# Cross-attention and mixture of experts on one core: key weights in three transfers, another order of heads and of context squares

**Profiler page.** How to read it: one execution, slowest core, us unless ns; L and a number is a source line. 1 busy time by engine, 2 the same in 40 slices (tenths; PEclk the granted TensorE clock), 3 DMA queues, 4 the chain that set the end, 5 groups by cost and what they waited for, 6 DMA issues and landing times.

```text
span 110.5 us, 1927 instructions
## 1 busy us (share of the span) xinstructions
PE 103.3 (93%) x659; PEld 82.3 (74%) x659; DVE 78.7 (71%) x162; ACT 71.3 (64%) x115; POOL 56.1 (51%) x102
## 2 busy tenths in 40 slices
PE   6999999998799999989969999998999999999990
PEld 6988777855468459439848998656689999999870
DVE  0267967747959859968994342583989998888871
ACT  5243775793379587856995618968488766777500
POOL 7823598888888898899489387302100000000000
PEclk9999999999999999999999999999999999999999
DMA  3999999699700983693000000000299200000002
GB/s 90 250 292 269 411 415 389 191 393 392 276 9 0 298 296 154 180 419 153 0 0 0 6 0 0 0 0 12 85 341 384 109 0 0 0 0 0 0 6 83
DMA packets 4573, 16.31 MB, mean 148 GB/s; under 512 B 605, under 2 KB 1515, under 8 KB 4307
## 3 DMA queue, kind: packets, MB, share of 16 engines
q1 hardware_dynamic: 4419, 15.95, 40.9%
q10 hardware_dynamic: 144, 0.23, 0.7%
HBM read 15.93 MB, written 0.25 MB: 146 GB/s over the span
## 4 chain that ended last, share of the span: by engine, by line
PE 65%; DVE 17%; ACT 9%; issue 5%; ACTq 0%; DVEq 0%
PE ring L878 6%; PE ring L880 6%; PE ring L879 6%; PE ring L745 5%; PE misc_ps L616 4%; PE score_ps L700 4%; ACT square_junk L994 4%; PE score_ps L896 4%; PE attn_ps L769 4%; PE ring L671 3%; PE score_ps L908 3%; PE score_ps L912 3%; PE score_ps L909 3%; DVE probs L1257 3%; PE ring L672 3%
## 5 line engine op out<-in xcount | busy, mean ns | idle before, releaser
L1128 ACT ACTIVATE keyproj<-ring 128x896 f32<-128x896 f32 x16 | 14.7, 920 | 8.6 <-PE ring L880 8.5
L769 PEld LDWEIGHTS attn_ps<-wkq_space,mixT 128*112 128x112 f32 x128 | 14.2, 177 | 2.6 <-issue 2.6
L769 PE MATMUL attn_ps<-wkq_space,mixT 128*112 128x128 f32 x128 | 15.2, 276 | 0.1
L878 PE MATMUL ring<-hT_hi,w_hi 128*128 128x448 f32 (+2 forms) x36 | 14.1, 392 | 0.2
L879 PE MATMUL ring<-hT_lo,w_hi 128*128 128x448 f32 (+2 forms) x36 | 12.6, 349 | 0.0
L880 PE MATMUL ring<-hT_hi,w_lo 128*128 128x448 f32 (+2 forms) x36 | 12.6, 349 | 0.0
L538 POOL TENSOR_TENSOR w_lo<-w_full,w_hi 128x256 fp32r<-128x256 f32 x16 | 11.7, 730 | 1.3
L1476 DVE TENSOR_TENSOR keyproj<-keyproj,ctx_space 128x896 f32<-128x896 f32 x11 | 11.9, 1085 | 0.0
L994 ACT ACTIVATE square_junk<-ctx_space 128x1500 bf16<-128x1500 f32 x8 | 11.6, 1448 | 0.3
L986 ACT ACTIVATE mixT<-ring 128x448 f32<-128x448 f32 x15 | 7.1, 549 | 4.8 <-PE ring L745 4.7
L1236 DVE TENSOR_REDUCE row_max<-score_ps 128x8 f32<-128x448 f32 x8 | 5.0, 621 | 5.8 <-PE score_ps L700 5.8
(11 more groups left out here) (191 smaller groups left out, 253.1 us busy)
## 6 DMA issues: line engine op xcount, KB each, us to landing
ctx_space<-in_ctx_dram SPq DMA_DIRECT2D x4, 1500.0 KB, 6.6
ctx_space<-gates_dram SPq DMA_DIRECT2D x1, 1568.0 KB, 8.8
wvo<-in_w_dram SPq DMA_DIRECT2D x3, 512.0 KB, 4.7
wvo<-in_wvo_dram SPq DMA_DIRECT2D x1, 1024.0 KB, 9.4
ctx_head<-in_w_dram SPq DMA_DIRECT2D x2, 512.0 KB, 5.0
wkq_space<-in_wkq_dram SPq DMA_DIRECT2D x2, 256.0 KB, 4.4
wkq_space<-in_wkq_dram SPq DMA_DIRECT2D x1, 512.0 KB, 6.1
mixT<-in_w_dram SPq DMA_DIRECT2D x1, 512.0 KB, 11.2
```

The costliest lines, as they stand in the source:

```text
L769: last = nc.tensor.matmul(attn_ps[0:ROWS, 0:D], mixT[:, s, :], M[:, s, :], start=(s == 0), stop=(s == HEADS - 1))
L878: nc.tensor.matmul(sums, hi, hT_hi[:, cols], start=True, stop=False)
L1128: nc.scalar.activation(hidden(e), ring[:, 2 * (e % 2):2 * (e % 2) + 2, 0:TOKENS], ACT.Silu).then_inc(S["hidden_ready"], 1)
```

**Timings so far.**

- median of 3 runs: 113.18 us (113.02 to 116.33)
- the profiled execution: 112.47 us, span 110.5 us
- TensorE matmul busy: 103.3 us (93%)
- TensorE weight load busy: 82.3 us (74%)
- VectorE busy: 78.7 us (71%)
- ScalarE busy: 71.3 us (64%)
- GpSimd busy: 56.1 us (51%)
- chain that ended last, by engine: TensorE 65%, VectorE 17%, ScalarE 9%, issue 5%

**Computes.**

```python
q, k, v = split(LN(x) @ w_q), split(ctx @ w_k), split(ctx @ w_v)
scores = q @ k.T * 64 ** -0.5 + (1 - mask) * -10000.0     # causal: key <= query
x = x + tanh(g_xattn) * (softmax(scores) @ v) @ w_o
n = LN(x)
masked = top-2 of softmax(n @ router_w), divided by its sum
routed = sum over e of masked[:, e] * ffn_e(n)            # silu(rms(n) @ W1) @ W2
x = x + tanh(g_ffn) * (routed + ffn_shared0(n) + ffn_shared1(n))
```

**Change tried.** The weights of keys and queries are laid out by chunk of two heads and come in three transfers of 1, 3 and 4 chunks, where two transfers of half the rows and one of the other four chunks came. The folds of the first two heads (0 and 4 in the order of the banks) go to the score banks, and the others follow when the second transfer has landed; heads are projected in the order 0, 4, 1, 2, 3, 5, 6 and on. Six heads instead of four stand ahead of the last key folds. The opening filler products are 28 instead of 38; those behind the folds, behind the second half of the first pair's transposes and in the last pair are gone.
ScalarE and VectorE copy the banks out in a new order. M2 stands ahead of the second normalisation, and M3 goes to ScalarE. One mix of each of the first three pairs goes from ScalarE to VectorE. One context square stands behind each pair's roundings and one behind the exponentials of the next, instead of two behind the exponentials. The first batch's mix of the first and of the last pair is made in two halves of its columns. The second context transfer is issued earlier.

```diff
+KEY_PIECES = [(0, 1), (1, 4), (4, CHUNKS)]
+KEY_ORDER = [0, 4, 1, 2, 3, 5] + list(range(6, HEADS))
 RING_JOBS = (
-    ["A0", "A1"] + [f"K{s}" for s in range(4)] + ["A2", "A3"]
-    + [f"K{s}" for s in range(4, 8)] + ["xnT"] + [f"K{s}" for s in range(8, HEADS)]
+    ["A0", "A1"] + [f"K{s}" for s in KEY_ORDER[0:6]] + ["A2", "A3"]
+    + [f"K{s}" for s in range(6, 10)] + ["xnT"] + [f"K{s}" for s in range(10, HEADS)]
     + [f"M{g}" for g in range(GROUPS)]
...
 RING_BANKS = 4
-WARM_PRODUCTS = 38
+WARM_PRODUCTS = 28
 SPLIT_PRODUCTS = 4
-LAST_PRODUCTS = 6
 FIRST_PRODUCTS = 6
-FOLD_PRODUCTS = 10
...
-DVE_MIX = f"C{PAIRS - 1}.0.1"
+DVE_MIXES = [f"C{t}.1.1" for t in range(PAIRS - 1)] + [f"C{PAIRS - 1}.0.1"]
 SPLIT_JOBS = [j for j in RING_JOBS if j[0] in "AP"]
-ACT_JOBS = [j for j in RING_JOBS if j in SPLIT_JOBS or (j[0] == "C" and j != DVE_MIX)
-            or j in ("K15", "M0", "M1") or (j[0] == "K" and int(j[1:]) % 2 == 0)]
+ACT_JOBS = [j for j in RING_JOBS if j in SPLIT_JOBS or (j[0] == "C" and j not in DVE_MIXES)
+            or j in ("K15", "M0", "M1", "M3") or (j[0] == "K" and KEY_ORDER.index(int(j[1:])) % 2 == 0)]
 DVE_JOBS = [j for j in RING_JOBS if j in SPLIT_JOBS or j not in ACT_JOBS]
...
-        first_fold = attn_ps[:, 0:D]
-        other_heads = bank("A0")[:, D:4 * D].rearrange("p (c d) -> p c d", c=3)
+        first_fold = score_ps[:, :, 0:D]
+        def first_factors(space):
+            return space[:, 0:8, :].rearrange("p (g i) d -> p g i d", g=2)[:, :, 0, :]
...
                 return [xnT[:, :, 0:Q]], bank(job, TOKENS).rearrange("p (b q) -> p b q", b=B)
+            if job in ("A0", "A1"):
+                g = int(job[1:])
+                return ([dst[:, 4 * g + 1:4 * g + 4, :] for dst in (A_hi, A_lo)],
+                        bank(job)[:, D:4 * D].rearrange("p (c d) -> p c d", c=3))
             if kind in "AM":
...
-            for g in range(2):
-                rows = slice(HEAD * g, HEAD * g + HEAD)
-                sp.dma_start(wkq[rows, 0, :, :, :], A["wkq"][rows, 0, :, :, :])\
-                    .then_inc(wkq_first_loaded[g], 16)
+            def keys_and_queries(n):
+                a, z = KEY_PIECES[n]
+                sp.dma_start(wkq[:, a:z, :, :], A["wkq"][:, a:z, :, :]).then_inc(wkq_loaded[n], 16)
+            for n in range(2):
+                keys_and_queries(n)
             sp.dma_start(x_rows[:, :, :], A["x_rows"]).then_inc(S["x_loaded"], 16)
-            sp.dma_start(wkq[:, 1, :, :, :], A["wkq"][:, 1, :, :, :]).then_inc(wkq_loaded, 16)
+            keys_and_queries(2)
             sp.dma_start(columns[:, :], A["columns"]).then_inc(S["columns_loaded"], 16)
...
             context(0)
+            context(1)
             sp.wait_ge(S["ctx_lo_ready"], 1)
...
                 .then_inc(S["w1_pair_loaded"], 16)
-            context(1)
             sp.dma_start(w2_whole[:, 0:SHARED, :, :], A["w2_shared"]).then_inc(S["w2_shared_loaded"], 16)
...
-            def fold(n, kind, left, right):
+            def fold(kind, n, left, right, heads=range(4)):
...
-                for i in range(4):
+                for i in heads:
...
-            def fold_last_keys():
-                pe.wait_ge(wkq_loaded, 16)
-                fold(1, "A", lambda rows, c: wkq[rows, 1, 0, c - 4, :],
-                     lambda rows, c: wkq[rows, 1, 1, c - 4, :])
+            def key_weights(rows, c):
+                return wkq[rows, c, 0, :]
+            def query_weights(rows, c):
+                return wkq[rows, c, 1, :]
...
-                fold(n, "M", lambda rows, c: wvT[rows, c, :], lambda rows, c: wo[rows, c, :])
+                fold("M", n, lambda rows, c: wvT[rows, c, :],
+                     lambda rows, c: wo[rows, c, :])
+            pe.wait_ge(wkq_loaded[0], 16)
...
-                pe.wait_ge(wkq_first_loaded[g], 16)
-                for i in range(4):
-                    rows = slice(HEAD * g, HEAD * g + HEAD)
-                    c = head_of(g, i) // 2
-                    sums = ring[:, bank_of(f"A{g}"), i * D:(i + 1) * D] if g or i else first_fold
-                    last = nc.tensor.matmul(sums, wkq[rows, 0, 0, c, :], wkq[rows, 0, 1, c, :],
-                                            start=True, stop=True)
-                    if g == 0 and i == 0:
-                        last.then_inc(S["first_filled"], 1)
-                last.then_inc(S["ring_filled"], 1)
-            keep_warm(FOLD_PRODUCTS, misc_ps[:, 0:P])
+                rows = slice(HEAD * g, HEAD * g + HEAD)
+                nc.tensor.matmul(first_fold[:, g, :], key_weights(rows, 0), query_weights(rows, 0),
+                                 start=True, stop=True).then_inc(S["first_filled"], 1)
+            pe.wait_ge(wkq_loaded[1], 16)
+            fold("A", 0, key_weights, query_weights, range(1, 4))
+            def fold_last_keys():
+                pe.wait_ge(wkq_loaded[2], 16)
+                fold("A", 1, key_weights, query_weights)
...
-                if s % 4 == 0 and s or s == 1:
+                if s in (1, 5, 8, 12):
...
-            for s in range(4):
+            for s in KEY_ORDER[0:6]:
                 project_keys(s)
             fold_last_keys()
-            for s in range(4, 8):
+            for s in range(6, 10):
                 project_keys(s)
...
-            for s in range(8, 10):
+            for s in range(10, 12):
                 project_keys(s)
...
             scores(0, 0)
-            for s in range(10, HEADS):
+            for s in range(12, HEADS):
                 project_keys(s)
...
                     last.then_inc(S["ring_filled"], 1)
-                    if t == 0:
+                    if t == 0 and half == 0:
                         keep_warm(FIRST_PRODUCTS, attn_ps[:, 0:P])
-            def mix_context(t, bb):
-                cols = slice(bb * Q, (bb + 1) * Q)
-                for n, (weights, moving) in enumerate(((ctx_hi, probs_hi), (ctx_lo, probs_hi),
-                                                       (ctx_hi, probs_lo))):
-                    for half in range(2):
-                        if bb == 0 and n == 0:
-                            pe.wait_ge(S["act_drained"], ACT_JOBS.index(f"P{t}.{half}") + 1)
-                        if bb == 0 and n == 2:
-                            pe.wait_ge(S["dve_drained"], DVE_JOBS.index(f"P{t}.{half}") + 1)
-                    for odd in range(2):
-                        job = f"C{t}.{bb}.{odd}"
-                        if n == 0:
-                            wait_bank_free(pe, job)
-                        rows = slice(odd * SLOT, odd * SLOT + Q)
-                        last = nc.tensor.matmul(ring[:, bank_of(job), 0:8 * Q],
-                                                weights[rows, 2 * t + bb, :], moving[rows, :, cols],
-                                                start=(n == 0), stop=(n == 2))
-                        if n == 2:
-                            last.then_inc(S["ring_filled"], 1)
+            def mix_context(t, bb, halves):
+                batch = slice(bb * Q, (bb + 1) * Q)
+                for part in halves:
+                    chunks = slice(4 * part[0], 4 * part[-1] + 4)
+                    for n, (weights, moving) in enumerate(((ctx_hi, probs_hi), (ctx_lo, probs_hi),
+                                                           (ctx_hi, probs_lo))):
+                        for half in part:
+                            if bb == 0 and n == 0:
+                                pe.wait_ge(S["act_drained"], ACT_JOBS.index(f"P{t}.{half}") + 1)
+                            if bb == 0 and n == 2:
+                                pe.wait_ge(S["dve_drained"], DVE_JOBS.index(f"P{t}.{half}") + 1)
+                        for odd in range(2):
+                            job = f"C{t}.{bb}.{odd}"
+                            if n == 0:
+                                wait_bank_free(pe, job)
+                            rows = slice(odd * SLOT, odd * SLOT + Q)
+                            sums = bank(job, 8 * Q)[:, 4 * Q * part[0]:4 * Q * (part[-1] + 1)]
+                            last = nc.tensor.matmul(sums, weights[rows, 2 * t + bb, :],
+                                                    moving[rows, chunks, batch],
+                                                    start=(n == 0), stop=(n == 2))
+                            if n == 2 and part is halves[-1]:
+                                last.then_inc(S["ring_filled"], 1)
...
                 transpose_probs(t)
-                if t == PAIRS - 1:
-                    pe.wait_ge(S["shifted_ready"], 2 * PAIRS)
-                    keep_warm(LAST_PRODUCTS, score_ps[:, 0, 0:P])
                 if t == 0:
...
                     scores(t + 1, 0)
-                for bb in range(2):
-                    mix_context(t, bb)
+                mix_context(t, 0, [[0], [1]] if t in (0, PAIRS - 1) else [[0, 1]])
+                mix_context(t, 1, [[0, 1]])
                 if t + 1 < PAIRS:
...
-            act.wait_ge(S["first_filled"], 1)
```

(45 more changed lines are left out.)

**Outcome.** The kernel now needs 1.3% less time.

The changed kernel took 111.4 us (median of 5 runs, 110.95 to 113.29) against 113.18 us: ratio 0.9874, 95% interval 0.9846 to 0.9901, or 1.4 us less. Timed again beside other kernels it took 111.03 us against 113.01 us (0.9823, 0.9787 to 0.9858). So the gain is 1.4 to 2.0 us, where 1.6 us was forecast. Medians are over all executions, but ratios, and the gains in us worked out from them, leave out the slow executions, those over 1.5% above the fastest of their kernel.

The account below looks back on a forecast made before the run. Up to about 57 us the kernel was taken as a chain hopping between TensorE, ScalarE and VectorE, with TensorE nearly gapless behind it. Savings of 0.7 + 0.4 + 0.5 = 1.6 us take 113.2 to 111.6 us, range 110.0 to 113.3.

Parts of the forecast that it names:

- The experts behind the chain: Behind about 57 us TensorE runs nearly without a gap, so what the front saves should reach the end almost whole.
- The start: Up to the key projections: fillers dropped, folds alternated; first projection about 0.9 us earlier, 0.7 us left by the last key.
- The slow side: Opening: clock rises late, first six heads at half speed, eighteen products 0.2 us more each, 115.2 us; chance of slower 0.06.
- The first pair: Two copies of M (1.28 us) leave VectorE's way ahead of the probabilities' remainders; another 0.4 us saved.
- The boundaries between pairs: One context square moved behind the roundings, which start about 1.6 us earlier; three boundaries give 0.1 to 0.3 us each, 0.5 in all.
- The reason that the prediction gave for a limit: At the pair boundaries VectorE's residual and moments stand ahead of the remainders, so each gives only 0.1 to 0.3 us.

Follow-up runs that it names:

- the second profile: Profile of the changed kernel run once more with no edit, timed at 111.03 us against 113.01 us for the kernel before (0.9823).

**Why the prediction was right, and where its terms were not.**

111.6 us was forecast and 111.4 us measured; by the ratios the change saves 1.4 us (2.0 us in a second set of runs), where the sum of the prediction was 0.7 + 0.4 + 0.5 = 1.6 us.

**The main cause.** The kernel is a chain between engines up to about 57 us, and the change takes waits out of it in three places. Timed, the new start alone gave 1.1 us (ratio 0.9903) and the new order of the context squares alone 0.53 us (0.9953). In the traces the way from the last key projection to the first pair's output product became 0.45 us shorter (10.77 to 10.32 us). Together 2.1 us; 0.3 us is given back ahead of the experts, where the stage grew from 3.73 to 4.02 us.

**The experts behind the chain.** It was said that a gain of the front would reach the end almost whole. It does: 46.1 us from the first expert product to the last addition, before and after.

**The start (forecast 0.7 us).** The first projection was expected 0.9 us earlier and came 0.72 and 0.77 us earlier in two profiles. The transfer it depends on was used from 5.50 us and not, as was assumed, from 6.2 us; the folds then took 1.65 us. With the old start put back the kernel lost 1.05 us, with the new start alone it gained 1.1 us. The interval of the second figure is 0.7 to 1.5 us, so the term was hardly too large, and it is not shown that it was too small. The traces do not show where the gain comes from: in the profiled executions the last projection starts at 20.82 and 21.50 us, no earlier than the 20.79 us before, because the first matmuls ran at the low level. In the one trace of this start without slow matmuls (38 opening products, 111.48 us) it starts 0.23 us earlier than before. The other executions of the second set had shorter spans (108.3 to 109.4 us, against 110.0 us of its profile). That the clock rose earlier in them fits: the eight slow matmuls of that profile cost about 1.4 us by an estimate (8 x 0.17 us). It is not shown, and the execution profiled before (112.47 us) was one of that kernel's shortest, which makes a gain at the start look smaller in the traces.

**The slow side (forecast: the first six heads at half speed, 115.2 us).** It was right that slow matmuls at the start can happen, but they come with the old start too. The changed kernel ran its projections 0.37 us apart until 8.7 us in one profile and until 10.2 us in another. The new pairs with the old start, with ten more opening products, did so until 13.7 us in one execution (115.15 us). With 38 opening products none was slow in the profile, yet the kernel took 111.48 us: the projection of head 5 then waits behind VectorE's copy of head 4. The prediction had foreseen that this copy stops the banks for a moment; in the profiles with slow matmuls no such wait shows.

**The first pair (forecast 0.4 us).** Measured 0.45 us. With the copies of M put back the trace loses 0.27 us of it, with the first batch's mix in one piece 0.14 us. The prediction had given all of it to the copies and nothing to the halves.

**The boundaries between pairs (forecast 0.5 us).** Alone the squares gave 0.53 us in time and 0.7 us in the trace, but not as forecast, 0.1 to 0.3 us at each of three boundaries: the first became 0.38 us shorter, the second 0.35 us and the third not at all. The reason that the prediction gave for a limit holds at the third: in the kernel before, VectorE's remainders of the last pair start at 55.52 us right behind its own moments, without a wait for ScalarE, where those of the second pair wait 0.29 us for it. In the trace of the changed kernel the three boundaries became 0.8 to 1.1 us shorter in sum. With the squares put back they stay 0.38 us shorter than before (26.66 against 27.04 us), so other edits, which were not priced, gave part of it; no run tells which.

**The test of the shortcut (not in the forecast).** Its verdict stands at 58.94 us + 0.14 us in the second profile, and TensorE and VectorE go on only a microsecond later. The timeline of that stretch:

```profile
57.79 1.97 PE L784 MATMUL attn_ps<-wkq_space,mixT 128*112 128x128 f32 x16
...
58.16 0.73 POOL L561 TENSOR_TENSOR w_lo<-ctx_head,w_hi 128x256 fp32r<-128x256 f32 x1
58.25 0.65 DVE L1335 TENSOR_TENSOR guard_prod<-guard_pair 1x1 f32<-1x1 f32 x1
...
58.94 0.14 DVE L1337 TENSOR_SCALAR guard_ok<-guard_prod 1x1 int32<-1x1 f32 x1
...
60.02 0.51 DVE L1300 TENSOR_TENSOR hT_lo<-misc_ps,hT_hi 128x336 fp32r<-128x336 f32 x1 [0.94 <-DVE guard_ok L1337]
...
60.09 1.97 PE L784 MATMUL attn_ps<-wkq_space,mixT 128*112 128x128 f32 x16 [0.32 <-issue]
```

In the kernel before, the product of the verdict is shorter, and the 32 matmuls of the output product run without a gap:

```profile
58.68 0.73 POOL L550 TENSOR_TENSOR w_lo<-ctx_head,w_hi 128x256 fp32r<-128x256 f32 x1
59.05 0.37 DVE L1323 TENSOR_TENSOR guard_prod<-guard_pair 1x1 f32<-1x1 f32 x1
```

The first half of the output product ends at 59.76 us and the second starts at 60.09 us: 0.32 us idle, the size of what was given back. In both traces VectorE's product of one number ends with the GpSimd subtraction beside it, and the changed kernel comes to it earlier in that subtraction. With the squares alone it took 0.51 us and TensorE was idle for 0.17 us.

**With the squares put back** into the changed kernel the time lost was 1.4 us, of which the trace shows 0.7 us at most. The granted clock fell in eight of that kernel's twelve executions and in none of the changed kernel's six, which may be part of the other half; it stays open.

**Errors that cancelled in part.** With the measured terms the sum is 1.8 us (1.1 + 0.45 + 0.53 - 0.3), inside the measured 1.4 to 2.0 us. The 0.3 us behind the boundaries was left out of the prediction, and so was what the unpriced edits gave at them. The forecast of 0.5 us for the squares hit the sum though its split over the boundaries was wrong: that much was luck.

**What to carry to other kernels.**

Long work of no urgency (here 1.6 us of a square with its readout) belongs behind the short step that another engine waits for, one piece in each gap, not two in one. Before buying time at the start, look at what holds the stages behind it: with three copies of projected heads moved from VectorE to ScalarE and two the other way the first pair's output product came 0.67 us earlier and the first expert product only 0.28 us, because in the last pair VectorE then waited for GpSimd and worked beside it, and TensorE stood idle longer at the test of the shortcut. And read several executions before charging a start to an edit.

**What the runs showed of the hardware.**

- In the first 14 us the windows give a granted clock of 1.00 throughout, in the kernel before and after, though matmuls of 448 columns stand 0.37 us apart (the 1.2 GHz level) in one stretch and 0.20 us (near the 2.4 GHz level) in the next. Only the distance of the matmuls tells the level there (448 columns in 0.37 us are 1.2 columns a nanosecond); the fall at 68 us, with the same 0.37 us, is in the granted clock (0.50).
- TensorE's clock can fall behind a wait: with the normalised rows late it stood idle for 2.63 us up to 17.49 us, and the granted clock was 0.50 from 20 to 22 us.
- How long the low level lasts differs between executions of one kernel: to 8.7 us (four slow projection matmuls) and to 10.2 us (eight). The Trainium skill, "TensorE: Matmul & The Clock Gate", Part 1, says the number of slow first matmuls varies from run to run; the two profiles agree.
- VectorE's tensor_scalar on 112x128 rows took 1.12 us for four alone and 3.67 us beside a GpSimd subtraction of 2.41 us, ending after it; one of 0.34 us took 1.05 us beside a GpSimd multiplication of 1.04 us. The Trainium skill, "SBUF — State Buffer", section "SBUF: two separate sides", says that GpSimd and certain VectorE instructions (those in a two-port mode, or with two inputs in SBUF while GpSimd reads it) share one pair of ports, which one holds for its whole instruction while the other waits. Both rows agree with such a wait; no row shows the mode of the VectorE instructions.
